# SyncE's order in the tail of a fused tokenizer, state-space mixer and expert kernel: pad stores, weight and row loads

## Chip, cores and metric

The kernel runs on one core of a Trainium2 chip. The metric is the time of one execution in microseconds, taken on the device; of several runs the median counts.

## What is computed

64 images of 12 x 224 x 224 are summed over 16 x 16 patches and projected to 192 channels (196 tokens), 128 text tokens are appended (324 tokens), and two residual blocks follow: a mixer and a mixture of experts. The part that matters here is the second one, with 8 routed experts of which each token takes two:

```python
h = h + attn(layernorm(h))
x = layernorm(h)
gates, idx = top_k(softmax(x @ router_w), 2); gates /= gates.sum()
routed = sum_e gate_e * ((silu(x @ w_gate[e]) * (x @ w_up[e])) @ w_down[e])
shared = silu(x @ ws_gate) * (x @ ws_up) @ ws_down
alpha  = sigmoid(x @ sg_w + sg_b)
out = h + alpha * shared + (1 - alpha) * routed
```

## The kernel before

**Main part.** A loop of iterations handles two images (a pair) at a time, 32 pairs (`NP` = 32). Each engine has its steps of one iteration written out by hand as a string (`PE_ORDER`, `DVE_ORDER`, `ACT_ORDER`, `POOL_ORDER`, `SP_ORDER`); a step such as `wts:1@-3` is step `wts`, number 1, for the pair or group three behind the iteration. Engines run their steps in order and meet by semaphores. The shared expert and the mixer are computed from tiles in SBUF. For the routed experts GpSimd scatters each token's normalised row, with its gates and its output row number, into an HBM table `expert_rows` (L759), one region per expert; a small HBM table `block_table` says where each full block of 432 rows of one expert lies.

**Blocks.** A block is 432 rows of one expert. Three blocks make a group (`NG` = 30 groups, 90 full blocks, `LAST_FULL` = 90), worked on in the loop beside the pairs; 14 more (`TAIL_BLOCKS`) follow after the loop, when each expert's leftover is known. Block n's steps: its table entry (`load_table`, L517), its rows (`load_rows` L528, in the tail `tail_rows_load` L568), its weights of 1.15 MB into one of three buffers `wb` (`load_weights` L536, in the tail `tail_weights_load` L576), transposes, gate and up products (five matmuls for each of three parts, `block_up`), silu and multiplication, the down product (`block_down`), scaling into `y` (`block_scale`, L987, two buffers), and four indirect additions of `y` to the output rows in HBM by GpSimd (L779, in the tail L816), one after the other. An addition reads and writes output rows, so those of a block wait until those of the block before have landed (`s_add`, 64 a block); scaling block n waits until block n-2's have landed. In the tail TensorE makes the gate and up products of block t+1 before the down product of block t.

**Pads.** Behind the last row of each expert's region eight stores of 432 dummy rows each (`store_pads`, L583, HBM to HBM, 331 KB) fill what a partly filled block would read. They need the final row counts (`s_padu`, L1395). Before the change SyncE issues them in the last group's iteration, after rows 0 to 2 and weights 0 of that group.

**SyncE's order at the end.** Store of pair 31's first image, table of the last group (after the block table's entries have landed), weights of block 87, rows of 87 to 89 (after the last pair's scatters have landed), the eight pad stores, store of pair 31's second image, weights of 88 and 89 (each when the down product of the block three back is done, which frees its buffer), then `first_tail_loads`: table of the 14 last blocks, rows of four of them, and then weights and rows of the tail in turns. Tail weights wait until the down product of the block three back is done and, from the fifth on, until the additions of the block five back have landed.

Of the kernel before, what the change touches and what calls it, by code (L numbers as in the profile page):

```python
# [113 lines left out]
def build(nc, x, txt, cw, ln_g, ln_b, W_in, b_in, W_conv, b_conv, W_xp, b_xp, W_dt, b_dt, W_us, b_us,  # L114
# [37 lines left out]
    with ctx:  # L152
# [336 lines left out]
        def _(sp):  # L489
# [19 lines left out]
            def load_table(j):  # L509
                if j.m is None and j.c == 0:  # L510
                    sp.wait_ge(s_init, 64)
                at = j.at(3)
                if j.m is not None:
                    sp.compute_val(at)
                wait_first(sp, (s_tabd, j.plus(2).at(16, 16)), (s_bgk, j.at(3, -3)))
                src = table[bass.ds(at, 3), :].rearrange("(o a) b -> o (a b)", o=1)
                sp.dma_start(tb[0:1, j.z, :], src.bitcast(U32)).then_inc(s_tb[j.z], 16)  # L517
                sp.dma_start(eb[0:TM, j.z, :], src.broadcast_to([TM, 12])).then_inc(s_tb[j.z], 16)
# [50 lines left out]

            def tail_weights_load(t):  # L570
                sp.wait_ge(s_bdown, LAST_FULL + t - 2)
                if t >= 4:

                    sp.wait_ge(s_add, 64 * (LAST_FULL + t - 4))
                at = sp.value_load(tbt[0:1, 4 * t + 1:4 * t + 2], min_val=0, max_val=(NE - 1) * P)
                sp.dma_start(wb[t % 3][:, :].bitcast(F32), wx[bass.ds(at, P), :]).then_inc(s_wts[t % 3], 16)  # L576

# [7 lines left out]
            def first_tail_loads():  # L585
                sp.wait_ge(s_tabd, 16 * NP)
                sp.wait_ge(s_part_stored, 16)
                load_tail_table()
                for z in range(2):
                    for b in range(2):  # L590
                        sp.wait_ge(s_scat[z][b], 96 * (NP // 2))
                sp.wait_ge(s_tbt, 32)
                sp.wait_ge(s_pad, 16 * NE)
                for t in range(4):
                    tail_rows_load(t)

            TEXT_AT = {(0, 11): (Index(None, 0), 0), (0, 13): (Index(None, 0), 1), (1, 5): (Index(None, 1), 0), (1, 7): (Index(None, 1), 1)}
# [2 lines left out]
            def iteration(i):  # L600
                for name, b, c, off in SP_STEPS:
# [22 lines left out]
                    elif not exists(name, q):  # L624
                        continue
                    elif name == "text":
                        if q.m is None and q.c < 2:
                            continue
                        load_text(q, b)
                    elif name == "store":  # L630
                        store(q, b)
                    elif name == "tbl":
                        load_table(q)
                    elif name == "rows":
                        load_rows(q, b)
                    elif name == "wts":
                        load_weights(q, b)
                    else:
                        raise AssertionError(name)
                    if name in ("rows", "wts") and q.c == NG - 1:  # L640
                        group_loads.add((name, b))
                        if {("rows", 0), ("rows", 1), ("rows", 2), ("wts", 0)} <= group_loads and not begun:
                            begun.append(True)
                            store_pads()

            group_loads, begun = set(), []
            for c in range(RING):
                load_chunk(Index(None, 0), c)
            iterations(SP_STEPS, iteration)

            first_tail_loads()

            for t in range(4):
                tail_weights_load(t)
                if t < 3:
                    tail_rows_load(4 + t)
            for t in range(4, TAIL_BLOCKS):
                tail_weights_load(t)
                if t + 3 < TAIL_BLOCKS:
                    tail_rows_load(t + 3)  # L660
            for b in range(2):
                sp.wait_ge(s_out[b], 16 * NP)
            sp.wait_ge(s_add, 64 * (LAST_FULL + TAIL_BLOCKS))
# [1153 lines left out]
```

## Time and profile before

| | us |
|---|---|
| median of 3 runs | 2558.41 (2557.42 to 2559.56) |
| profiled execution | 2549.66 |
| its span | 2547.9 |
| TensorE busy | 2329.7 (91%) |
| VectorE busy | 2179.1 (86%) |
| ScalarE busy | 1389.6 (55%) |
| GpSimd busy | 1407.7 (55%) |

All rows come from one profiled execution; times in them are microseconds from the span's start unless marked ns. PE is the matmul part of TensorE, DVE is VectorE, ACT ScalarE, POOL GpSimd, SPq the queue of SyncE, which only issues transfers. A row of a timeline gives start, duration, engine, line, operation, what it writes and reads, how often, and in brackets the idle time before it and what ended it. PEclk is the granted clock of TensorE as a share of full speed, DMA share the mean busy share of the core's 16 DMA engines. The idle time of an engine off the path costs nothing.

### The profile page before, as it was taken

The page shows a single profiled execution, that of the slowest core. Times are in us where ns is not written, and L with a number is a line of the kernel's source. Part 1 is how long each engine was busy: PE and PEld are TensorE (multiplying, and loading weights), DVE is VectorE, ACT ScalarE, POOL GpSimd, SP SyncE. Part 2 cuts the span into 40 slices and gives each one's busy share as a digit, 9 for nine tenths or more (in the row PEclk, how much of TensorE's full clock was granted, in tenths as well). Part 3 has the DMA queues.
Part 4 walks back from the last instruction along what each step waited for, and adds up shares of the span by engine and source line. Part 5 has one row for each costly group of instructions (what it writes and reads, how often), then busy time and mean ns, then how long its engine had stood idle before and what let it go on. Part 6 is the DMA issues. An engine that isn't in the chain of part 4 may idle for free.

```text
span 2547.9 us, 51309 instructions
## 1 busy us (share of the span) xinstructions
PE 2329.7 (91%) x15666; PEld 2197.1 (86%) x15666; DVE 2179.1 (86%) x7357; ACT 1389.6 (55%) x3371; POOL 1407.7 (55%) x1474
## 2 busy tenths in 40 slices
PE   3488899999999999999999999999999999998673
PEld 2378889999999999999999999999999999997663
DVE  4688999999999999999999999999999999874331
ACT  0455456556656556565556566556665566653432
POOL 2133336555555656665555556566665555666555
PEclk9689999999999999999999999999999999998886
DMA  5455556666666666666666666666666665456661
GB/s 170 145 174 180 166 178 167 177 176 171 168 183 170 171 179 173 179 172 180 176 173 167 177 185 161 176 178 175 176 177 176 176 171 157 96 130 177 170 161 42
DMA packets 348429, 423.82 MB, mean 166 GB/s; under 512 B 59267, under 2 KB 312516, under 8 KB 334716
## 3 DMA queue, kind: packets, MB, share of 16 engines
q1 hardware_dynamic: 256242, 353.63, 43.5%
q0 software_dynamic: 86048, 64.96, 16.4%
q10 hardware_dynamic: 5866, 1.95, 0.4%
q8 instruction: 127, 2.08, 0.3%
q14 instruction: 146, 1.20, 0.1%
HBM read 329.47 MB, written 95.78 MB: 167 GB/s over the span
## 4 chain that ended last, share of the span: by engine, by line
PE 45%; DVE 31%; issue 9%; DMA 6%; POOL 4%; ACT 2%; SPq 1%; ACTq 1%; DVEq 0%; POOLq 0%
PE gu L1522 16%; PE misc L1522 13%; PE acc L1522 12%; DVE pooled L1105 5%; DMA out_dram<-y,idx 4%; DVE conv L1134 3%; DVE hid L1310 3%; DVE res L1316 2%; POOL out_dram L816 2%; PE misc L1544 2%; DMA ring<-in_x_dram 2%; POOL out_dram L779 2%; PE misc L1624 2%; DVE gsc L1239 1%; DVE stats L1115 1%
## 5 line engine op out<-in xcount | busy, mean ns | idle before, releaser
L779 POOL DMA_INDIRECT out_dram<-y,idx x360 | 586.2, 1628 | 181.0 <-issue 107.5
L759 POOL DMA_INDIRECT expert_rows<-xnf,pos x384 | 385.7, 1004 | 175.0 <-issue 114.1
L1522 PE MATMUL acc<-dnw,hid 128*108 128x192 f32 x2304 | 440.7, 330 | 0.0
L1105 DVE TENSOR_REDUCE pooled<-ring 128x28 f32<-128x448 f32 x672 | 396.4, 610 | 45.3 <-DMA ring<-in_x_dram 44.0
L736 POOL TENSOR_TENSOR rstd<-rstd,power 108x3 f32<-108x3 f32 x128 | 142.9, 1116 | 524.4 <-DVE negm L1123 524.4
L1522 PEld LDWEIGHTS acc<-dnw,hid 128*108 128x108 f32 x2304 | 366.9, 174 | 6.1
L1134 DVE SCALAR_TENSOR_TENSOR conv<-xin,taps,conv 128x324 f32<-128x324 f32 x576 | 323.2, 562 | 15.7
L1522 PE MATMUL gu<-mlpA_hi,upA_hi 128*128 128x324 f32 x768 | 284.7, 371 | 0.2
L1522 PE MATMUL misc<-actw,conv 128*108 128x224 f32 x1152 | 243.3, 357 | 8.0 <-ACT conv L913 6.5
L1522 PE MATMUL gu<-mlpC,upC_lo 128*128 128x324 f32 x768 | 240.1, 313 | 0.0
L1522 PE MATMUL gu<-mlpA_hi,upA_lo 128*128 128x324 f32 x768 | 239.3, 312 | 0.0
L1522 PE MATMUL gu<-mlpA_lo,upA_hi 128*128 128x324 f32 x768 | 239.2, 311 | 0.0
L1522 PE MATMUL gu<-mlpC,upC_hi 128*128 128x324 f32 x768 | 239.1, 311 | 0.0
L1522 PE MATMUL gu<-xA_hi,wb 128*128 128x432 f32 x624 | 206.7, 413 | 18.0 <-DMA wb<-expert_weights 13.2
L959 ACT ACTIVATE hid<-gu 128x324 f32<-128x324 f32 x384 | 168.1, 438 | 96.8 <-PE acc L1522 68.5
L1522 PEld LDWEIGHTS misc<-actw,conv 128*108 128x108 f32 x1152 | 197.3, 176 | 25.1 <-issue 5.1
L745 POOL TENSOR_TENSOR h<-h,yz 108x384 f32<-108x384 f32 (+1 forms) x128 | 119.8, 936 | 157.2 <-ACT yz L919 148.4
L1310 DVE TENSOR_TENSOR hid<-gu,hid 128x324 f32<-128x324 f32 x384 | 188.6, 492 | 12.3 <-PE gu L1522 5.3
L987 ACT ACTIVATE y<-acc,gk 108x192 f32<-108x192 f32 x416 | 140.5, 423 | 99.7 <-DMA out_dram<-y,idx 86.3
L1522 PE MATMUL acc<-wb,dA_hi 128*108 128x192 f32 x832 | 158.7, 274 | 38.5 <-ACT y L987 34.3
L1522 PE MATMUL gu<-xC,wb 128*128 128x432 f32 x624 | 176.1, 364 | 0.0
L1522 PEld LDWEIGHTS acc<-wb,dA_hi 128*108 128x108 f32 x832 | 122.3, 186 | 48.4 <-issue 48.1
(304 smaller groups left out, 6254.7 us busy)
## 6 DMA issues: line engine op xcount, KB each, us to landing
ring<-in_x_dram SPq DMA_DIRECT2D x1344, 112.0 KB
wb<-expert_weights SPq DMA_DIRECT2D x104, 1152.0 KB, 6.4
rows<-expert_rows SPq DMA_DIRECT2D x93, 330.8 KB
out_dram<-res SPq DMA_DIRECT2D x64, 243.0 KB
out_dram<-y,idx POOLq DMA_INDIRECT x416
expert_weights<-wb SPq DMA_DIRECT2D x8, 768.0 KB, 8.3
expert_rows<-xnf,pos POOLq DMA_INDIRECT x384
h<-in_txt_dram SPq DMA_DIRECT2D x64, 81.0 KB
```

The source lines that it names most:

```text
L736: pool.tensor_tensor(rstd[0:TM, k, :], rstd[0:TM, k, :], power[0:TM, :], ALU.pow).then_inc(chain_sem, 1)
L745: pool.tensor_tensor(h[0:TM, q.z, b, m, :], h[0:TM, q.z, b, m, :], yz[0:TM, b, m, 0:D], ALU.add)
L759: pool.indirect_dma_start(xs[:, :], bass.IndirectOffsetOnAxis(ap=pos[0:TM, q.z, b, 3 * r + m:3 * r + m + 1], axis=0), xnf[0:TM, q.z, b, m, ...
L779: pool.indirect_dma_start(out_rows, bass.IndirectOffsetOnAxis(ap=idx[0:TM, j.z, n, t:t + 1], axis=0), y[0:TM, p, t, :], None, compute_op=A ...
L816: pool.indirect_dma_start(out_rows, bass.IndirectOffsetOnAxis(ap=idx[0:TM, j.z, n, k:k + 1], axis=0), y[0:TM, (j.z + n) % 2, k, :], None, ...
L959: act.activation(hid[:, u % 3, :], gu[:, 2 * slot_no("gate", u), 0:L], ACT.Silu).then_inc(s_sil, 1)
L987: ins = act.activation(y[0:TM, p, t, :], acc[0:TM, t // 2, D * (t % 2):D * (t % 2 + 1)], ACT.Copy, scale=gk[0:TM, p, 1, t:t + 1])
L1105: dve.tensor_reduce(pooled[:, tile, 2 * G * j:2 * G * (j + 1)], ring[:, c % RING, :].rearrange("p (t k) -> p t k", k=PATCH), AX_X, ALU.add ...
L1134: dve.scalar_tensor_tensor(conv[:, b, e, :], xin[:, e, 2 - j:2 - j + L], taps[:, e, 2 - j:3 - j], conv[:, b, e, :], ALU.mult, ALU.add).the ...
L1310: dve.tensor_tensor(hid[:, u % 3, :], gu[:, 2 * slot_no("gate", u) + 1, 0:L], hid[:, u % 3, :], ALU.mult).then_inc(s_hid, 1)
L1316: ins = dve.scalar_tensor_tensor(res[0:TM, b, m, :], acc[0:TM, m // 2, D * (m % 2):D * (m % 2 + 1)], alpha[0:TM, q.z, b, m:m + 1], hf[0:TM ...
L1522: return nc.tensor.matmul(dst, w, m, start=start, stop=stop)
```

## The change

Three things are reordered on SyncE; no computation changes.

- The eight pad stores are issued ahead of the last group's table load instead of after its rows.
- Weights of the last group's second and third block (88, 89) wait, besides their buffer, until the additions of the block four back have landed; all 14 tail weight loads wait so too (before: only from the fifth on, and five back).
- Only two tail blocks' rows are loaded in `first_tail_loads`, not four; then each step loads the weights of t and the rows of t+2.

```diff
             def tail_weights_load(t):
                 sp.wait_ge(s_bdown, LAST_FULL + t - 2)
-                if t >= 4:
-
-                    sp.wait_ge(s_add, 64 * (LAST_FULL + t - 4))
+
+                sp.wait_ge(s_add, 64 * (LAST_FULL + t - 3))
...
-                for t in range(4):
+                for t in range(2):
                     tail_rows_load(t)
...
                     elif name == "tbl":
+                        if q.c == NG - 1:
+                            store_pads()
                         load_table(q)
                     elif name == "rows":
                         load_rows(q, b)
                     elif name == "wts":
+                        if q.c == NG - 1 and b:
+
+                            sp.wait_ge(s_add, 64 * (LAST_FULL - 3 + b - 3))
                         load_weights(q, b)
...
-                    if name in ("rows", "wts") and q.c == NG - 1:
-                        group_loads.add((name, b))
-                        if {("rows", 0), ("rows", 1), ("rows", 2), ("wts", 0)} <= group_loads and not begun:
-                            begun.append(True)
-                            store_pads()
-
-            group_loads, begun = set(), []
+
...
-            for t in range(4):
+            for t in range(TAIL_BLOCKS):
                 tail_weights_load(t)
-                if t < 3:
-                    tail_rows_load(4 + t)
-            for t in range(4, TAIL_BLOCKS):
-                tail_weights_load(t)
-                if t + 3 < TAIL_BLOCKS:
-                    tail_rows_load(t + 3)
+                if t + 2 < TAIL_BLOCKS:
+                    tail_rows_load(t + 2)
```

## Rows read from the trace of the kernel before

**Rows 1.** Page, part 4: the chain that ended last, share of the span by engine

```profile
PE 45%; DVE 31%; issue 9%; DMA 6%; POOL 4%; ACT 2%; SPq 1%; ACTq 1%; DVEq 0%; POOLq 0%
```

**Rows 2.** Timeline of GpSimd: first addition of blocks 85, 86, 87, 88 and 90

```profile
2331.57 1.58 POOL L779 DMA_INDIRECT out_dram<-y,idx  x1 [6.50 <-ACT y L987]
...
2348.17 1.58 POOL L779 DMA_INDIRECT out_dram<-y,idx  x1 [9.36 <-DMA out_dram<-y,idx]
...
2363.63 1.58 POOL L779 DMA_INDIRECT out_dram<-y,idx  x1 [8.22 <-DMA out_dram<-y,idx]
...
2377.53 1.58 POOL L779 DMA_INDIRECT out_dram<-y,idx  x1 [6.65 <-DMA out_dram<-y,idx]
...
2398.70 1.58 POOL L816 DMA_INDIRECT out_dram<-y,idx  x1 [3.80 <-DMA out_dram<-y,idx]
```

**Rows 3.** Timeline of GpSimd: first addition of blocks 91 and 95

```profile
2409.18 1.58 POOL L816 DMA_INDIRECT out_dram<-y,idx  x1 [3.23 <-issue]
...
2450.14 1.58 POOL L816 DMA_INDIRECT out_dram<-y,idx  x1 [2.60 <-DMA out_dram<-y,idx]
```

**Rows 4.** Timeline of the SyncE queue around the last group

```profile
2302.88 0.38 SPq L507 DMA_DIRECT2D out_dram<-res  x1
2309.38 0.26 SPq L517 DMA_DIRECT2D tb<-block_table  x1
...
2313.00 0.38 SPq L536 DMA_DIRECT2D wb<-expert_weights  x1
2320.99 3.27 SPq L528 DMA_DIRECT2D rows<-expert_rows  x3
2325.25 9.83 SPq L583 DMA_DIRECT2D expert_rows<-expert_rows  x8
...
2336.76 3.49 SPq L536 DMA_DIRECT2D wb<-expert_weights  x2
...
2349.86 4.38 SPq L568 DMA_DIRECT2D ring<-expert_rows  x4
```

**Rows 5.** Timeline of the SyncE queue: the weights of block 95

```profile
2409.05 0.35 SPq L576 DMA_DIRECT2D wb<-expert_weights  x1
```

**Rows 6.** Waits of the SyncE queue from 2300 to 2360 us: total, times, longest

```profile
SPq L517 <- DMA block_table<-ent,slot: 6.0, 1, 6.0
```

**Rows 7.** Windows: length, busy PE PEld DVE ACT POOL, PEclk, DMA share, GB/s

```profile
2307.04:2317.52 10.48, 10.48 (x66) 10.33 (x65) 3.73 (x9) 3.38 (x8) 7.74 (x9) 1.00 0.50 139
...
2329.28:2337.23 7.95, 5.99 (x24) 5.30 (x23) 1.81 (x3) 2.28 (x6) 4.75 (x3) 0.50 0.88 254
2337.23:2347.32 10.09, 5.62 (x37) 5.08 (x37) 4.38 (x12) 4.25 (x10) 1.58 (x1) 0.84 0.94 298
...
2425.09:2428.76 3.67, 2.98 (x15) 2.52 (x14) 0.00 (x0) 0.00 (x0) 1.57 (x1) 1.00 0.77 117
```

**Rows 8.** Issue to landing: weight loads, then loads, scatters and stores of expert_rows

```profile
DMA to landing us min/median/max: 5.0/5.3/8.9
...
DMA to landing us min/median/max: 3.7/4.2/4.9
```

**Rows 9.** Timelines of TensorE, then ScalarE, around blocks 85 to 88

```profile
2325.35 0.95 PE L1624 MATMUL misc<-ident,rows 108*128 108x108 f32 x4 [3.42 <-DMA rows<-expert_rows]
...
2345.82 1.06 PE L1522 MATMUL gu<-xA_hi,wb 128*128 128x432 f32 x2 [4.47 <-DMA wb<-expert_weights]
...
2329.92 1.35 ACT L987 ACTIVATE y<-acc,gk 108x192 f32<-108x192 f32 x4 [2.40 <-PE acc L1522]
...
2339.99 1.35 ACT L987 ACTIVATE y<-acc,gk 108x192 f32<-108x192 f32 x4
...
2352.59 1.35 ACT L987 ACTIVATE y<-acc,gk 108x192 f32<-108x192 f32 x4 [1.52 <-PE acc L1522]
```

**Rows 10.** Timeline of TensorE in the last 14 blocks

```profile
2414.35 0.62 PE L1522 MATMUL gu<-xA_hi,wb 128*128 128x432 f32 x2 [0.25 <-DMA wb<-expert_weights]
...
2420.12 0.65 PE L1522 MATMUL acc<-wb,dA_hi 128*108 128x192 f32 x2 [2.60 <-ACT y L987]
```

## The prediction

> **What bounds the kernel now.** Over the whole span TensorE and VectorE share the chain that ended last [rows 1], but the change touches only SyncE's order from about 2303 us on, so that share says nothing of it. I read next what ends last in that stretch: the timeline of GpSimd, then the queue that issues the loads, then the engines that feed GpSimd.
>
> Numbers of blocks count from 0; blocks 87 to 89 are the last group, 90 to 103 the tail. Each block ends in four indirect additions, and the next block's may start only when these have landed. From block 85 on GpSimd starts each set of additions at 2331.57, 2348.17, 2363.63, 2377.53 us and block 90's at 2398.70 us; the reader is to see the reason in brackets: before 86, 87 and 88 it idled 9.36, 8.22 and 6.65 us for the landing of the last addition [rows 2]. In the tail the same wait is 2.60 us, and the distance is (2450.14 - 2409.18) / 4 = 10.24 us a block [rows 3]. The tail is thus a chain of additions with a floor of 10.24 us; the products are off the path there (TensorE waits 2.60 us for a scaled result that itself waits for a landing [rows 10]). What bounds blocks 85 to 88 is the landing time, not the issue.
>
> Why it is long there: the DMA engines. In the window of block 85's landing they are 0.94 busy, in a landing of the tail 0.77, with 298 against 117 GB/s moved [rows 7]. The queue shows by what: eight pad stores from 2325.25 to 2335.08, two weight loads from 2336.76, four row loads from 2349.86 [rows 4].
>
> **The change part by part.**
>
> *Fewer transfers beside a landing.* Periods of 85 to 86, 86 to 87 and 87 to 88 are 16.60, 15.46 and 13.90 us [rows 2]. If only loads at the start of an issue remain, each falls to 10.24: 6.36 + 5.22 + 3.66 = 15.24 us. From 88 to 90 it takes 21.17 us, 10.6 a block [rows 2]; that I leave. Lower bound of the saving: only the first term, since pads certainly leave it, less what follows; upper: all 15.24.
>
> *Pads moved ahead of the table load.* They need the pad positions, made by VectorE's L1395 in the iteration before, long before SyncE waits for the block table; so the new place adds no wait of its own. SyncE idled 6.0 us for that table [rows 6]; the pads take 9.83 us of its time [rows 4]. The table load (2309.38), with it the weights of block 87 (2313.00), go some 9.83 - 6.0 = 3.8 us later, the latter to about 2317 plus what the table load waits behind pads. Queued behind on SyncE are the rows of 87, which waited for the scatters until 2320.99 [rows 4]; that hides the 3.8 us of issue. It doesn't hide the transfers. The DMA engines were half busy (0.50 over 10.48 us) where the pads now go, and 0.88 busy while the pads ran [rows 7]: about 9.83 x 0.88 = 8.7 us of engine time against 10.48 x 0.50 = 5.2 us free there: a leftover of 3.5 us, less what is free in the 3 us ahead of that window, and block 87's weights now right beside the last scatter. Who waits: TensorE for these rows (3.42 us idle, until 2325.35), behind it in order block 85's down product, its scaling at 2329.92, and block 85's additions at 2331.57 [rows 9, 2]. So a delay d of these rows moves the whole rest. No row shows this arrangement; bounds: 0 (all inside the wait for the scatters) and 9.5 us (a whole weight landing of 5.3 and a pad landing of 4.2 in front [rows 8]). I take 2.5, what is left after that.
>
> *Weights of blocks 88 and 89 wait for additions.* Block 88's (84 landed) no longer stand behind the pads: both conditions hold by about 2330 plus d, against an issue at 2336.76 [rows 4]. It lands before TensorE asks: it idled 4.47 us for it before 2345.82 [rows 9]. The wait would then be for the split of block 88's input, so I count only 2 us of that. It matters: block 87 is scaled at 2352.59 now [rows 9], and its additions would be due at 2331.57 + 2 x 10.24 = 2352.1; 2 us earlier and done after 1.35 us it is at 2351.9, just in time. Block 86 is scaled by 2339.99 + 1.35 = 2341.34, due at 2341.8: also just in time, nothing to spare. Block 89's weights now wait for block 85's landing, about 2341, landing at 2347 (bound 8.9 us: 2350) [rows 8]; TensorE has the up products of 88 and the down product of 87 to do before it uses them, so they are hidden. Behind that wait stand the tail's table load, its wait and the first row loads, used only from the tail on.
>
> *Two first row loads instead of four, tail weights one block later.* Two loads of 331 KB leave the landing of block 86, but two and the tail's table may fall in it: 1.5 us of cost, between 0 and 5.6 (its present 8.22 less the tail's 2.60 [rows 2, 3]). Rows come now two blocks ahead, still behind the weights of the same step, so hidden.
>
> *The loop that this closes.* The weights of tail block t+1 are asked for when block t-3 has landed, so as block t-2 starts; TensorE makes block t+1's up products before block t's down product. From the present tail: issue 2409.05 to first product 2414.35, 5.3 us; then 5.77 less 2.60 of waiting, 3.2 us, to the down product [rows 5, 10]; at most 4 us from there to the scaling (2325.35 to 2329.92 less the transposes) and 1.35 [rows 9]: 13.9 us, against two periods, 20.5, until block t's additions are due. Spare: 6.6 us; now it is a period more. One more block of the tail has weights beside its issue: 0.3 us, bounded by 0 and 1.
>
> The Trainium skill ("DMA: Bandwidth & Descriptors", Queues, rings and completion order) says that a DMA engine takes turns between queues by whole packets of some 9 to 17 descriptors, not by single descriptors. What this case shows is only that landings lengthen beside loads, 9.36 against 2.60 us of idling [rows 2, 3]; no row shows a turn. By that rule the last scatter would stand behind most of a weight load, near the upper bound of d, and the sum would be that of the second rival.
>
> **Sum.** 15.24 - 2.5 - 1.5 - 0.3 = 10.9, taken as 11 us. The profiled execution took 2549.66 us (span 2547.9): it becomes 2538.7. The median of the runs, 2558.41, is 8.75 us above the profiled one and I carry that difference over: 2547.4 us.
>
> **The rivals.**
>
> *Landings stay long.* If the 8.22 and 6.65 us before blocks 87 and 88 come from something other than loads at the end of an issue, only the pads' part goes: 6.36 - 2.5 = 3.9, time 2554.5. For it: the DMA engines are 0.77 busy even in the tail's landings [rows 7]. Against: those landings take 2.60 with the same loads a few us ahead [rows 3, 5]. 0.11.
>
> *Rows of block 87 come late.* d at its bound of 9.5 (pads, weights and scatters one after another): 15.24 - 9.5 - 1.8 = 3.9, time 2554.5. For it: half-busy engines get eight stores of 331 KB at once [rows 7]. Against: 6.0 us of waiting ahead of the table load [rows 6]. 0.12.
>
> *The weights become the loop's bound, slower.* One mechanism: from issue to scaled result takes longer than two periods. The point is 20.5 us, so a landing of 12 us instead of 5.3; slower over all from 23.0, since (23.0 - 20.5) / 2 x 13 blocks = 16 us eats the gain and 5 more. At 23.5: 19.5 - 11 = 8.5 us, time 2567. For it: the longest landing here is 8.9 us [rows 8] and TensorE's granted clock is 0.50, the 1.2 GHz level, where it has paused for the rows [rows 7, 9], which lengthens products. Against: 8.9 alone gives 17.5, still inside. 0.06.
>
> *It changes nothing that counts,* because other work (products of blocks 86 and 87, which have nothing to spare) sets the same times: gain under 5 us beside the cases above. 0.04.
>
> **How the numbers follow.** Forecast 0.67 (gain 6 to 16), rivals 0.11, 0.12, 0.06, 0.04. Within 0.2%, which is 5.1 us and about what a measurement can tell from no change, lie the two at 3.9 for the most part (0.15) and most of the last; part of them goes over 5.1. Faster 0.75, same 0.18, slower 0.07. The range goes from a gain of 16 (d at nothing, one us more from block 88 to 90) to 2.5 us, which takes in the first two rivals: 2542.4 to 2555.9.
>
> **What would show it.** In the changed kernel's timeline: pad stores begin about 2304 us and the table load about 2314; the rows of 87 are issued at 2321 to 2325; idle before the additions of 86, 87, 88 falls to 3 to 5 us each, their distance to 10.3 to 12; each tail weight load stands at the start of an addition; period of the tail unchanged at 10.2. Wrong if TensorE shows waits for weights of over 3 us in the tail, if additions wait for the scaled result rather than for a landing, or if those of block 85 start after 2336.

## The result

| | before | changed |
|---|---|---|
| median, first comparison | 2557.91 (2556.94 to 2559.56, 4 runs) | 2538.73 (2538.63 to 2542.8, 4 runs) |
| profiled execution | 2549.66 | 2538.63 |
| its span | 2547.9 | 2536.9 |

The ratio is 0.9928, with a 95% interval of 0.9911 to 0.9945. Two later comparisons of the same two kernels gave 0.9954 (0.9940 to 0.9968) and 0.9944 (0.9931 to 0.9958). The kernel is faster, by 19.2 us in the first and 11.9 and 13.7 us in the later ones; 2547.4 was forecast, a gain of 11, with a range of 2542.4 to 2555.9. 2538.73 lies outside that range, the medians of the later comparisons, 2543.26 and 2542.54, just inside it. The profiled execution of the kernel before is none of the four runs beside it, whose lowest is 2556.94; that of the changed kernel is one of its four.

The page of the changed kernel (the span, TensorE's busy time, the chain by engine) hardly differs from the one before:

```profile
span 2536.9 us, 51313 instructions
...
PE 2330.8 (92%) x15666; PEld 2195.9 (87%) x15666; DVE 2180.3 (86%) x7357; ACT 1392.9 (55%) x3371; POOL 1408.6 (56%) x1474
...
PE 45%; DVE 33%; issue 9%; DMA 5%; POOL 3%; ACT 3%; SPq 2%; ACTq 1%; DVEq 0%; POOLq 0%
```

Its timeline of GpSimd, first additions of blocks 84 to 90, against [rows 2] (line 773 is 779 of before, 810 is 816):

```profile
2315.84 1.61 POOL L773 DMA_INDIRECT out_dram<-y,idx  x1 [0.30 <-issue]
...
2332.89 1.58 POOL L773 DMA_INDIRECT out_dram<-y,idx  x1 [9.51 <-ACT y L981]
...
2343.16 1.58 POOL L773 DMA_INDIRECT out_dram<-y,idx  x1 [3.03 <-ACT y L981]
...
2354.39 1.58 POOL L773 DMA_INDIRECT out_dram<-y,idx  x1 [3.75 <-DMA out_dram<-y,idx]
...
2364.58 1.58 POOL L773 DMA_INDIRECT out_dram<-y,idx  x1 [2.95 <-DMA out_dram<-y,idx]
...
2374.78 1.58 POOL L773 DMA_INDIRECT out_dram<-y,idx  x1 [2.95 <-DMA out_dram<-y,idx]
...
2385.18 1.58 POOL L810 DMA_INDIRECT out_dram<-y,idx  x1 [3.06 <-DMA out_dram<-y,idx]
```

The idle before blocks 86, 87 and 88, 9.36, 8.22 and 6.65 us in [rows 2], is now 3.03, 3.75 and 2.95. The distance from block 84's to block 85's first addition has grown (2332.89 - 2315.84 = 17.05).

SyncE's queue, against [rows 4]:

```profile
2302.67 10.24 SPq L582 DMA_DIRECT2D expert_rows<-expert_rows  x8
2313.02 0.40 SPq L517 DMA_DIRECT2D tb<-block_table  x1
...
2318.91 0.38 SPq L536 DMA_DIRECT2D wb<-expert_weights  x1
2320.21 3.19 SPq L528 DMA_DIRECT2D rows<-expert_rows  x3
...
2332.17 11.17 SPq L536 DMA_DIRECT2D wb<-expert_weights  x2
...
2349.72 1.75 SPq L568 DMA_DIRECT2D ring<-expert_rows  x2
2354.49 0.37 SPq L575 DMA_DIRECT2D wb<-expert_weights  x1
...
2364.72 0.37 SPq L575 DMA_DIRECT2D wb<-expert_weights  x1
```

The pads run where SyncE was idle, and from 2354 us each weight load stands at the start of a block's additions (2354.49 beside 2354.39, 2364.72 beside 2364.58). The chain of waits, in order of time, tells what replaced the wait for the scatters:

```profile
2313.47 4.48 DMA eb<-block_table
...
2320.21 6.32 DMA rows<-expert_rows
...
2326.66 0.95 PE misc L1618 x4
```

Block 87's table entry lands 4.48 us after its issue behind the pads; its weights go out next and its rows 1.3 us later, landing 6.32 us on. The table load is now on the path, but counted from block 84's first addition the rows are issued only 0.9 us later than before (4.37 against 3.47 us). The larger part of the delay is their landing: from issue to TensorE's start 6.45 us against 4.36, with the DMA engines 0.96 busy at 294 GB/s in that time against 0.78 at 161. Three rows of TensorE (releaser in brackets), against [rows 9]:

```profile
2326.66 0.95 PE L1618 MATMUL misc<-ident,rows 108*128 108x108 f32 x4 [6.43 <-DMA rows<-expert_rows]
...
2345.46 0.64 PE L1516 MATMUL gu<-xA_hi,wb 128*128 128x432 f32 x2 [2.58 <-DVE xC L1121]
...
2390.90 1.06 PE L1516 MATMUL gu<-xA_hi,wb 128*128 128x432 f32 x2 [3.25 <-DMA wb<-expert_weights]
```

It waits 6.43 us for block 87's rows (3.42 before), no longer for block 88's weights, and in the tail 3.25 us for weights, which hurts nobody as the next rows of GpSimd's timeline show:

```profile
2416.57 1.58 POOL L810 DMA_INDIRECT out_dram<-y,idx  x1 [2.98 <-DMA out_dram<-y,idx]
...
2465.46 1.58 POOL L810 DMA_INDIRECT out_dram<-y,idx  x1 [5.90 <-issue]
```

In the tail the wait before an addition is 2.98 us; before the change most were 2.8 to 3.0 (the 2.60 of [rows 3] is a low one). One stop of 5.90 us without a releaser stands in the middle of block 97's additions; it was 4.81 us in the kernel before.

### The profile page after: what moved, and what is told of

Same layout as the page of the kernel before. It is cut to its first block, busy times and chain, and to the rows that moved or that the text cites. A ratio compares the mean times of both kernels' runs of the same rounds, so it can differ in the third digit from the quotient of the medians.

```text
span 2536.9 us, 51313 instructions
## 1 busy us (share of the span) xinstructions
PE 2330.8 (92%) x15666; PEld 2195.9 (87%) x15666; DVE 2180.3 (86%) x7357; ACT 1392.9 (55%) x3371; POOL 1408.6 (56%) x1474
## 4 chain that ended last, share of the span: by engine, by line
PE 45%; DVE 33%; issue 9%; DMA 5%; POOL 3%; ACT 3%; SPq 2%; ACTq 1%; DVEq 0%; POOLq 0%
PE gu L1516 16%; PE misc L1516 13%; PE acc L1516 12%; DVE pooled L1099 5%; DVE conv L1128 4%; DVE hid L1304 3%; DMA out_dram<-y,idx 3%; DVE res L1310 2%; POOL out_dram L810 2%; PE misc L1538 2%; DMA ring<-in_x_dram 2%; PE misc L1618 2%; DVE gsc L1233 1%; DVE stats L1109 1%; DVE sc L1175 1%
## 5 line engine op out<-in xcount | busy, mean ns | idle before, releaser
L1516 PE MATMUL gu<-xA_hi,wb 128*128 128x432 f32 x624 | 212.7, 423 | 48.9 <-DMA wb<-expert_weights 41.5
L1516 PE MATMUL gu<-xC,wb 128*128 128x432 f32 x624 | 181.5, 373 | 0.0
L1516 PEld LDWEIGHTS gu<-xA_hi,wb 128*128 128x128 f32 x624 | 112.2, 201 | 55.5 <-issue 46.9
L1516 PE MATMUL acc<-wb,dA_hi 128*108 128x192 f32 x832 | 151.8, 264 | 7.5 <-DVE res L1310 4.3
```

Source lines behind the costliest of these rows:

```text
L1516: return nc.tensor.matmul(dst, w, m, start=start, stop=stop)
```

## The experiments

The whole-kernel times of single executions differ by several us, so next to each median stand distances within one profiled execution: from block 84's first addition to 85's, from 85's to 90's, and from 90's to the last addition. A ratio is to the runs of the kernel before that were made beside that kernel, so ratios compare better across rows than medians do: the medians of before were 2555.12 beside a0, e1 and e2, 2556.95 beside e3, e4b, e5 and e6, 2554.0 beside e4d, e7, e8b and e10, and 2556.22 beside a1 and e11. a0 and a1 are the changed kernel once more. "Period" is the distance between the first additions of two blocks in sequence, "the crowded stretch" the one from block 84's to block 90's.

| kernel | median, us | ratio to before (95%) | 84 to 85 | 85 to 90 | 90 to last |
|---|---|---|---|---|---|
| before | 2557.91 | | 14.05 | 67.13 | 141.14 |
| changed | 2538.73 | 0.9928 (0.9911, 0.9945) | 17.05 | 52.29 | 143.63 |
| a0_after | 2543.26 | 0.9954 (0.9940, 0.9968) | 17.42 | 54.06 | 143.50 |
| a1_after | 2542.54 | 0.9944 (0.9931, 0.9958) | 16.98 | 52.56 | 143.34 |
| e1_pads_only | 2548.67 | 0.9977 (0.9966, 0.9988) | 16.73 | 63.96 | 140.87 |
| e2_waits_only | 2544.42 | 0.9957 (0.9944, 0.9971) | 14.01 | 60.80 | 142.91 |
| e5_tail_as_before | 2548.89 | 0.9963 (0.9948, 0.9978) | 16.80 | 64.12 | 141.53 |
| e6_four_rows | 2546.18 | 0.9954 (0.9939, 0.9970) | 17.12 | 55.89 | 142.10 |
| e7_group_no_wait | 2543.36 | 0.9950 (0.9936, 0.9965) | 17.88 | 53.31 | 142.69 |
| e8b_pads_twice | 2548.66 | 0.9983 (0.9973, 0.9993) | 23.78 | 53.28 | 142.92 |
| e4b_beside_landing | 2534.89 | 0.9910 (0.9889, 0.9931) | 16.50 | 52.77 | 141.46 |
| e4d_mid_issue | 2563.24 | 1.0032 (1.0016, 1.0048) | 16.80 | 52.97 | 166.61 |
| e3_pads_before_store | 2541.94 | 0.9943 (0.9924, 0.9962) | 15.84 | 53.02 | 142.36 |
| e10_pads_and_table_early | 2540.85 | 0.9944 (0.9932, 0.9956) | 16.87 | 53.52 | 142.71 |
| e11_one_row_ahead | 2537.97 | 0.9928 (0.9914, 0.9941) | 16.22 | 52.19 | 144.56 |

### Parts of the change: pads alone, waits alone, tail as before, last group without wait

Pads alone (e1): `store_pads()` ahead of `load_table(q)` for the last group, all else as in the kernel before.

> Only the pad stores move ahead of the last group's table load; weights and rows are asked for as before. Theory A (the landings are long because of what is transferred beside them, pads for block 85, weights and rows for 86 and 87): period 85 to 86 falls from 16.6 to about 11 to 12, 86 to 87 and 87 to 88 stay at 13 to 15, block 85's additions start 2 to 3 us later; 3 to 4 us gained against a profile of 2549.66, and 3 to 12 against the runs near 2558. Rival (pads alone are the cause, the loads' order does nothing): as fast as the changed kernel, within 2 us.

Median 2548.67. Periods: 85 to 86 11.48, 86 to 87 13.25, 87 to 88 17.90; block 85 comes 2.7 us later after block 84 (16.73 against 14.05). The first period falls as the theory said and the rival is out: e1 is 5.4 us above a0 on the same chip, pads alone are not the change. The third, 17.90, is longer than the 13 to 15 expected and the 13.90 of before; two weight loads of the tail, 3.6 us apart, and two row loads are issued during block 87's additions.

Waits alone (e2): the changed kernel with the pads back behind the last group's rows.

> The new waits of weights and the two first row loads, with the pad stores at their old place behind the rows of the last group. Theory A: block 85's period stays at 14 to 17 us by the pads, those of 86 and 87 fall to 10.2 to 12; block 85's additions start 3 us earlier than in the changed kernel; gain 8 to 11 us, 3 to 4 less than the whole change. Rival (pads alone): no gain.

Median 2544.42, 10.7 us under before where the changed kernel beside it has 11.9; the intervals of the two ratios overlap, so that the medians don't tell them apart. The profiled execution, 2550.69, was the slowest of the five. First additions of blocks 86 and 88:

```profile
2353.32 1.58 POOL L777 DMA_INDIRECT out_dram<-y,idx  x1 [8.93 <-DMA out_dram<-y,idx]
...
2377.49 1.58 POOL L777 DMA_INDIRECT out_dram<-y,idx  x1 [6.77 <-DMA out_dram<-y,idx]
```

Idle before 86 is 8.93 us, the pads' part; the period 86 to 87 is 10.15, but 87 to 88 is 14.02 (idle 6.77), which the theory had not: there two row loads at 2362.03, weights at 2364.72 and another row load at 2365.87 stand beside one block's additions.

The tail's wait as before, all else changed (e5):

```diff
-                sp.wait_ge(s_add, 64 * (LAST_FULL + t - 3))
+                if t >= 4:
+                    sp.wait_ge(s_add, 64 * (LAST_FULL + t - 4))
```

> The changed kernel with the tail's weights waiting as before (from the fifth on, for the block five back); pads, the last group's waits and the two first row loads as changed. Theory: weights of blocks 90 to 93 come back beside the additions of 86 to 88, whose periods go to 11 to 15 us: 2 to 6 us slower than the changed kernel. Rival (the tail's own wait doesn't matter, the last group's does): same within 1 us. Of the 2.5 us that the stretch from block 90 on takes more than before, this tells whether the wait's shift by a block makes it: then it goes back by about 2.

Median 2548.89, 5.6 us above a0 on the same chip; by the ratios, 0.9963 against 0.9954 and 0.9944, 2 to 5 us slower, with intervals that overlap. From block 85 to 90 it takes 64.12 us against 52.3 to 54.1. SyncE's loads and block 88's first addition:

```profile
2353.10 1.70 SPq L568 DMA_DIRECT2D ring<-expert_rows  x2
2355.78 0.37 SPq L576 DMA_DIRECT2D wb<-expert_weights  x1
...
2360.61 0.37 SPq L576 DMA_DIRECT2D wb<-expert_weights  x1
...
2364.30 0.37 SPq L576 DMA_DIRECT2D wb<-expert_weights  x1
...
2376.78 1.58 POOL L774 DMA_INDIRECT out_dram<-y,idx  x1 [11.25 <-DMA out_dram<-y,idx]
```

Weights of blocks 90, 91 and 92 go out within 9 us, with row loads between, and GpSimd idles 11.25 us before block 88 for block 87's landing; before block 90 it idles 6 us. The stretch from block 90 on goes back by 2.1 us to 141.53 (before 141.14). So in this execution the tail's wait is worth 10 to 12 us between blocks 85 and 90, the largest part of the change, and costs 2 later. It isn't the whole: by the medians e5 keeps 8.1 us of gain without it. The parts overlap, since pads (e2: 60.80 against 52.3 to 54.1) and tail waits lengthen the same landings, and can't be added up.

The last group without its wait (e7; the three lines ahead of `load_weights` taken out):

> The changed kernel without the new wait of the weights of blocks 88 and 89 (the tail's waits and pads as changed). Both weights are then issued as soon as their buffers are free, about 2331 to 2341 us, those of 89 one to two us before block 85's landing instead of after it. Theory (bytes beside a landing): period 85 to 86 of 10.3 to 12, the tail's table and first rows come 1 to 2 us earlier and the period 86 to 87 falls to 10.3 to 12; in sum within 1.5 us of the changed kernel, so that this wait is worth next to nothing. Rival (each of the waits is worth some us): period 85 to 86 of 13 us or more.

Median 2543.36, 85 to 86 in 10.14, 85 to 90 in 53.31 against 52.3 to 54.1. As the theory said, this wait is worth nothing that three runs can measure.

Four rows ahead instead of two (e6):

```diff
-                for t in range(2):
+                for t in range(4):
                     tail_rows_load(t)
...
-                if t + 2 < TAIL_BLOCKS:
-                    tail_rows_load(t + 2)
+                if t + 4 < TAIL_BLOCKS:
+                    tail_rows_load(t + 4)
```

> The changed kernel with four tail blocks' rows loaded first, as before, and each step then four ahead. Theory: four row loads of 331 KB instead of two fall beside block 86's landing: period 86 to 87 of 12 to 15 us against 11.2 and 12.8; 1 to 3 us slower there. Against it stands a stop of GpSimd without a releaser in the tail, 4.8 us in the kernels with the old order of rows and 5.9 in those with the new, where a row load is issued just ahead of it: here no row load is left by then, so 4.8 if the row load makes the difference, 5.9 if not.

Median 2546.18. The place was wrong, the size right: 86 to 87 takes 10.24, since the tail's table landed late and the four rows went out at 2356.73 only; 87 to 88 takes 14.62. First addition of block 88, and the second addition of block 97:

```profile
2373.25 1.58 POOL L773 DMA_INDIRECT out_dram<-y,idx  x1 [7.38 <-DMA out_dram<-y,idx]
...
2473.71 1.58 POOL L810 DMA_INDIRECT out_dram<-y,idx  x1 [4.79 <-issue]
```

The idle of 7.38 us is the four rows' price, one block later than expected. The stop is 4.79 us.

### Place or bytes

All loads of a tail step moved against the additions, their number and order unchanged. In the first (e4b), a one-element memset of GpSimd after the fourth addition releases SyncE from block 94 on; in the second (e4d) it stands after the second addition, as the cut shows.

```diff
-                sp.wait_ge(s_add, 64 * (LAST_FULL + t - 3))
+                if t < 4:
+                    sp.wait_ge(s_add, 64 * (LAST_FULL + t - 3))
+                else:
+                    sp.wait_ge(s_initc, 3 + t - 3)
...
                 for k in range(4):
+                    if k == 2:
+                        pool.memset(marks[:, t:t + 1], 0.0).then_inc(s_initc, 1)
                     pool.indirect_dma_start(...)
```

> The changed kernel, but from tail block 4 on weights (and the rows behind them) are asked for when the last addition of the block four back has been issued, told by a one-element memset of GpSimd after it, so about 3 us earlier than its landing and right beside it. Same loads, same order, another phase. Theory (loads lengthen a landing that they run beside): idle before the additions goes from 3.0 to 6 to 8 us and the period from 10.3 to 13 to 15 for some 10 blocks, 30 to 50 us slower. Rival (landings in the crowded stretch were long for another reason): idle stays 3 to 4 us, time within 5 us of the changed kernel (the memsets cost under 0.3 us a block).

The median of two runs is 2534.89, not 30 us slower than the changed kernel. How much of it is gain isn't shown: its profiled execution had the shortest start of all (the last section), 2.5 us shorter than that of the changed kernel, and from block 84 to the last addition it took 210.73 us against 212.9 to 215.0. The weights and the addition after them:

```profile
2413.54 0.35 SPq L579 DMA_DIRECT2D wb<-expert_weights  x1
...
2415.56 1.79 POOL L814 DMA_INDIRECT out_dram<-y,idx  x1 [2.99 <-DMA out_dram<-y,idx]
```

and the landing before it, from the chain of waits:

```profile
2410.95 3.71 DMA out_dram<-y,idx
```

The weights go out 2.0 us ahead of the next addition and the idle stays 2.99. The transfers weren't beside the landing yet: an addition starts 0.9 us after the landing before it (2410.95 + 3.71 = 2414.66), so the issue came only 1.1 us before its end, and from 2412.80 to 2414.70 us the core moved 63 GB/s, in the 1.8 us after that 302. So this run doesn't decide between the two.

> As the run before with the memset, but GpSimd now tells SyncE after the second of the four additions, so from tail block 4 on weights and rows (1.48 MB a block, as before) are issued some 4.5 us into the issue of the additions, and their transfers lie right beside the landing of the fourth. The run before issued them 2 us ahead of the landing's end and moved nothing. Phase theory (a landing is lengthened by what is still in the DMA engines' queues when the last addition is issued): idle before the additions 5 to 8 us, period 12.5 to 15, 20 to 45 us slower. Volume theory (only more bytes in a period than fit in it lengthen it; 1.5 MB fit, 2.2 to 5 MB in the runs with old waits or four rows don't): period stays 10.2 to 10.6.

A weight load of SyncE, then the first additions of blocks 92 and 93:

```profile
2419.74 0.35 SPq L579 DMA_DIRECT2D wb<-expert_weights  x1
...
2415.27 1.58 POOL L816 DMA_INDIRECT out_dram<-y,idx  x1 [5.84 <-DMA out_dram<-y,idx]
...
2428.52 1.58 POOL L816 DMA_INDIRECT out_dram<-y,idx  x1 [6.00 <-DMA out_dram<-y,idx]
```

and the landing between the two blocks' additions:

```profile
2420.94 6.68 DMA out_dram<-y,idx
```

Issued 4.5 us into the additions (2415.27 to 2419.74), the same 1.48 MB lengthen each wait to 5.8 to 6.0 us and the period to 13.1; 90 to last goes from 143.6 to 166.6, the median to 2563.24, slower than before. With the bytes unchanged, the place alone costs 2.8 us a block: the landing of the fourth addition takes 6.68 us from its issue where it took 3.71. That loads beside a landing lengthen it is shown by this run.

### Bytes in one window

The changed kernel with the pads ahead of the last pair's first result store, and the tail's table ahead of its second (e10).

> A version that should beat the change: pad stores ahead of the last pair's first result store (worth 1.2 us in its own run: 15.84 against 17.05 and 17.42), and the tail's table loaded ahead of the last pair's second result store, so that the first two row loads follow block 89's weights at once, beside the issue of block 86's additions, and not 6 us later beside their landing. Expected: period 86 to 87 falls from 11.2 to 12.8 to 10.2 to 10.6, from block 84's to block 90's additions 67.5 to 69 us against 69.3 and 71.5; 2 to 3 us faster than the changed kernel, 2539 to 2541. Rival (the rows lengthen the landing wherever they stand): no gain beyond the 1.2.

```profile
2347.33 1.58 POOL L777 DMA_INDIRECT out_dram<-y,idx  x1 [2.99 <-DMA out_dram<-y,idx]
...
2359.93 1.58 POOL L777 DMA_INDIRECT out_dram<-y,idx  x1 [5.32 <-DMA out_dram<-y,idx]
```

The period 86 to 87 is 12.60, no shorter; the median, 2540.85, is in the expected place, but its ratio to before, 0.9944, is that of the changed kernel (0.9954 and 0.9944): no gain over it is shown. The first row loads were issued at 2348.58, 1.25 us after block 86's first addition, right behind block 89's weights (2347.2): 1.15 + 2 x 0.33 = 1.81 MB at the start of a window lengthen its landing, where the tail's 1.48 MB don't. With the same two row loads issued 4.6 to 7.0 us into it the window takes 11.2 to 12.8 us too, in eight executions (changed, a0, a1, e3, e4b, e4d, e7, e8b). In the last kernel (e11) one of the two row loads is taken out of this window (rows one block ahead of the weights, not two):

> The early pads and the early table, and rows asked for one block ahead of the weights instead of two: the window of block 86's additions then holds the weights of 89 and one row load (1.48 MB as in the tail) where it held two row loads (1.81 MB, period 12.6 in the run with the early table). Expected: period 86 to 87 of 10.2 to 10.6, from block 84's additions to the last 209 to 211 us against 213.0 and 215.0 of the changed kernel; 2 to 4 us faster than it. Rival (the first row loads lengthen this landing by their place, not by their bytes): period stays 11.2 to 12.8.

```profile
2345.50 1.58 POOL L777 DMA_INDIRECT out_dram<-y,idx  x1 [3.75 <-DMA out_dram<-y,idx]
...
2355.95 1.58 POOL L777 DMA_INDIRECT out_dram<-y,idx  x1 [2.92 <-DMA out_dram<-y,idx]
```

The idle before block 87 falls from 5.32 to 2.92 us, the period from 12.60 to 10.45. In these two executions it is the bytes; that the second row load also stands later in the window than the first stays untested as a cause. Over all the kernel is at 2537.97 against 2542.54 of the changed one on the same chip, but their intervals overlap and the profile doesn't show that gain: from block 84's first addition to the last it takes 212.97 us, not the 209 to 211 expected, against 212.88 of a1, as it gives back 0.7 us at block 86 and 1.6 at block 100. The profiled executions of the two differ by 2.6 us, and their first 410 us alone by 3.0.

### The delay of block 87's rows

The pads one step further ahead (e3):

> The changed kernel with the pad stores one step further ahead, in front of the last pair's first result store, for which SyncE idled 17 us; the pad rows' places are known at 2296 us. Theory (the delay of block 87's rows, 3.0 to 3.7 us, is pad transfers in front of table, weights and scatters): the rows land 1 to 3 us earlier and the distance from block 84's to block 85's additions falls from 17.1 back to 14 to 15.5; 2 to 3 us faster than the changed kernel. Rival (the delay is SyncE's issue time or the scatters' own): unchanged within 0.5 us, or slower, because the pads now run beside block 83's additions.

Block 84 to 85 takes 15.84 us against 16.98 to 17.42, just above the 14 to 15.5 expected, but the later kernels with the same edit gave 16.87 and 16.22: some 0.8 us on average, not 2 to 3. The rows say why so little:

```profile
2317.58 0.38 SPq L536 DMA_DIRECT2D wb<-expert_weights  x1
2325.27 3.19 SPq L528 DMA_DIRECT2D rows<-expert_rows  x3
...
2328.53 0.95 PE L1618 MATMUL misc<-ident,rows 108*128 108x108 f32 x4 [6.06 <-DMA rows<-expert_rows]
```

The weights now go out together with the last scatter, the rows have landed 3.3 us after their issue, but that issue waits 6.5 us for the scatters and comes 6.4 us after block 84's first addition (2318.91), against 3.5 to 4.2 in the six executions of the kernel before. There the weights had gone out over 7 us ahead of the rows, and both landings were short. So block 87's own weights lengthen either the rows' landing (changed kernel: 6.2 to 7.2 us to TensorE's start, against 3.7 to 4.4) or the scatters' (e3), whichever they stand beside. This is read from the rows; no run moves these weights alone, and in the changed kernel the store of pair 31's second image, 3.2 us behind the rows, can have its share.

The pads doubled (e8b):

> The changed kernel with a second store of the same 331 KB behind each pad store, to a scratch tensor: the pads' transfers doubled, 0.54 us of issue more for each, 4.3 us. Nothing of the result changes. Theory (the 2.5 to 3.5 us by which block 87's rows come late are the pads' transfers in the DMA engines, which are half free there): distance from block 84's to block 85's additions 17.1 plus 6 to 10 us. Rival (issue time of SyncE only): plus 0 to 4.3 us.

```profile
2319.90 0.41 SPq L518 DMA_DIRECT2D tb<-block_table  x1
...
2329.22 3.19 SPq L529 DMA_DIRECT2D rows<-expert_rows  x3
...
2341.27 1.58 POOL L775 DMA_INDIRECT out_dram<-y,idx  x1 [16.51 <-ACT y L983]
```

Block 85's additions come 23.78 us after block 84's (2317.49) instead of 17.05, 6.7 us later. Counted from block 84's first addition, the table load is issued 5.2 us later than in the changed kernel (+2.4 against -2.8), the weights follow it after 8.0 us instead of 5.9, as its landing behind the pads takes longer, and the rows land 0.6 us sooner after their issue. What the rows show is one chain, pads, then table, then weights and rows. The issue of the doubled pads took 16.2 us instead of 10.2, so the 6.7 us are the longer issue (5.2) and the table's slower landing (2.1), less 0.6. And the rows still take 5.8 us to TensorE's start, issued over 9 us behind the last pad and 1.3 us behind the weights: their landing is long without a pad store issued near it.

### How much is the change, how much the execution

> The kernel before, unchanged, for the difference of 8.75 us that lies between its profiled execution (2549.66) and the median of its runs (2558), and that the changed kernel doesn't have (2538.63 profiled, 2538.73 median). Theory A (the crowded landings of blocks 84 to 89 differ between executions): an execution near 2558 shows the extra 8 us in the additions of blocks 85 to 89, with idle before them of over 9.36, 8.22 and 6.65 us, and the start of block 84's additions stays at 2317.5 within 2 us. Theory B (something ahead of the tail, such as the start, differs): the additions of block 84 start 6 to 9 us later and the tail is as it was.

Its profiled execution took 2550.95 and lies low again (median of its runs 2555.04); it couldn't show the excess. The changed kernel beside it (a0), and once more beside other runs (a1):

> The changed kernel, unchanged, beside the others on one chip. Theory A: 2538 to 2540, with idle before the additions of blocks 86 to 90 of 3 to 4 us, as in its first profile, since nothing crowded is left that could differ between executions. Theory B: its runs spread as those of before do, and the ratio of medians is 0.9957 (11 us) and not 0.9928.

> The changed kernel once more, beside runs of the kernel before on the same chip. What is open is the size of the gain: 19.2 us by the medians of the first comparison, 11.9 by the second, 11.0 by the two profiled executions. Theory (single executions differ by up to 7 us in the first 410 us of the span, whatever the kernel, and by some us in crowded landings; a few runs of each can show 8 us more or less): gain of 10 to 14 us and again a spread of 2 to 4 us in the runs. Rival (the first comparison was right): 17 to 20 us.

2543.26 and 2542.54 against 2555.12 and 2556.22: gains of 11.9 and 13.7 us, and within the profile nearly the same stretches as in the first (table). a0's own theory, 2538 to 2540 with idle of 3 to 4 us, missed: 2543.26, with 5.05 us before block 87, and the ratio, 0.9954, is the other theory's. a1 came out as its theory said. Four more profiled executions of the kernel before then gave 2557.86, 2554.22, 2555.98 and 2549.32.

> The kernel before, unchanged, for one more profiled execution. Two of it (2549.66 and 2550.95) lie 4 to 8 us under the median of its runs. Theory A: an execution at 2555 to 2560 has the excess between block 84's additions and block 90's (over 81.2 and 83.3 us, up to 90), where landings are crowded; start as in the others (first result store after 400 us at 400 to 410). Theory B: it has it in the start (that store at 410 to 416) and 81 to 83 us there.

The other three had the same expectation. The first, at 2557.86, in the timeline of GpSimd, blocks 84 to 88 and 90:

```profile
2321.35 1.61 POOL L779 DMA_INDIRECT out_dram<-y,idx  x1 [0.30 <-issue]
...
2335.55 1.58 POOL L779 DMA_INDIRECT out_dram<-y,idx  x1 [6.92 <-ACT y L987]
...
2352.71 1.58 POOL L779 DMA_INDIRECT out_dram<-y,idx  x1 [9.91 <-DMA out_dram<-y,idx]
...
2368.80 1.58 POOL L779 DMA_INDIRECT out_dram<-y,idx  x1 [8.85 <-DMA out_dram<-y,idx]
...
2384.34 1.58 POOL L779 DMA_INDIRECT out_dram<-y,idx  x1 [8.29 <-DMA out_dram<-y,idx]
...
2407.09 1.58 POOL L816 DMA_INDIRECT out_dram<-y,idx  x1 [4.88 <-DMA out_dram<-y,idx]
```

From block 84 to 90 it takes 85.74 us where the profile of the prediction has 81.18; periods 17.16, 16.09, 15.54. The first result store after 400 us stands at

```profile
407.65 0.49 SPq L507 DMA_DIRECT2D out_dram<-res  x1
```

against

```profile
405.45 0.50 SPq L507 DMA_DIRECT2D out_dram<-res  x1
```

The other executions have it between 400.7 and 409.9 us, kernels of either kind mixed; from there to the store near 2010 us all take the same within 1.6 us. From block 84's first addition to the last, the six executions of the kernel before take 222.3, 223.8, 226.7, 225.6, 226.1 and 221.2 us, the three of the changed one 213.0, 215.0 and 212.9. So both theories hold a part: the start differs by up to 9 us between executions (403.7 to 407.7 in the kernel before, 403.2 to 408.1 in the changed one, the ends in variants of it), and the crowded stretch by 5.2 us in the kernel before, by 2.1 in the changed one.

## Why the prediction was right and wrong

**Direction and mechanism: right.** Landings were long because of transfers beside them, and moving these took the idle from 8 us to 3.

**The time: too high by 8.7 us, outside the range.** The sum for the profiled execution was 2538.7 and it took 2538.63. The step that failed is the one after it, "I carry that difference over": the 8.75 us between one profiled execution of the kernel before and the median of three other runs were taken for something that the changed kernel has too, with nothing in the range for the spread of single executions.

What the runs show in its place: in the changed kernel profiled execution and median differ by 0.1, 0.0 and 1.2 us, while single executions of the kernel before range from 2548.05 to 2562.56. The one that I read is 3.3 us under the mean of its six profiled executions (2553.0); 2.0 of these are in the stretch from block 84 on (222.3 against 224.3), whose contention the change removes (213.6 in the mean of three, 10.7 us of gain). The rest of the 8.75 us can't be placed, since no run of the first comparison of the kernel before was traced.

Not all of the miss is this step. The median of before less 11 would have been 0.9 and 2.7 us too high in the two later comparisons, and 8.2 in the first. There the changed kernel ran 4.5 and 3.8 us faster than later, and of the 4.6 and 5.1 us by which its first profiled execution beats the later two, 2.2 and 4.9 are in the first 410 us, which the change doesn't touch; the kernel before ran 1.0 to 3.9 us slower than in later comparisons. Why start and comparison differ so stays open.

**Term by term** (profiled executions):

| term | forecast | measured |
|---|---|---|
| periods 85 to 88 to the tail's, less 1.5 for rows and table | -13.7 | 67.13 to 52.29: -14.8 (85 to 90) |
| later rows of block 87, d | +2.5 | 14.05 to 17.05: +3.0 |
| one more block with weights beside it | +0.3 | 141.14 to 143.63: +2.5 |
| ahead of block 84 | 0 | 2317.52 to 2315.84: -1.7 |
| sum | -10.9 | -11.0 |

That the sum came out to a tenth is partly luck: what lies ahead of block 84 gave 1.7 us that I had not counted, the first term 1.1 more than forecast, the rows and the tail took 0.5 and 2.2 more. The 1.5 us for the first rows were right in kind: periods 85 to 88 lost 14.27 us of the 15.24.

*d.* The size was right, the reasoning not, so this is luck too: I had what is left of the pads' transfers in front of the rows. The rows show two other things. The table lands last (4.48 us from its issue, and the rows stand behind it and the weights in SyncE's order), which makes the rows' issue 0.9 us later; and the rows land 2.1 us slower, beside their own weights, which stood 8 us ahead before and stand 1.3 us ahead now (in the means of three and six executions 0.3 and 2.6 us). "So the new place adds no wait of its own" was wrong in effect: the pads' issue put the table in the scatters' place. The Trainium skill's rule of whole packets ("DMA: Bandwidth & Descriptors", Queues, rings and completion order) would have given d near 9.5 by way of the last scatter; here it is 3.0, and where a weight load does go out with the last scatter (e3, e10, e11) the rows' issue comes some 2 to 3 us later than before. No run shows a turn between queues.

*The waits.* I gave all of them the credit together. The tail's wait has the largest part of it (64.12 to about 53 between blocks 85 and 90), that of blocks 88 and 89 none that was measurable; and the first row loads in block 86's window cost 1 us in one execution and 2.5 in another (11.23 and 12.75 against 10.24), where I had 1.5.

*Blocks 86 and 87 with nothing to spare.* Right: block 86's additions are released by the scaled result (idle 3.03 by ScalarE), block 87 is scaled from 2351.18 on, done 1.9 us ahead. That is one of my marks for a wrong forecast ("if additions wait for the scaled result"), and it cost nothing, as a landing releases the next ones after 2.95 us. Block 88's weights are no longer waited for, and the wait is for the split of its input: 2.58 us in place of 4.47, the 2 us that I had counted.

*The loop of the tail's weights.* Right that it doesn't bind: TensorE waits for weights now, 36.3 us in ten waits from 2400 us on, up to 10.0, and the period stays near 10.2 to 10.3. My mark for a wrong forecast, "waits for weights of over 3 us in the tail", was badly chosen, since a wait of an engine off the path proves nothing. What it missed is the 2.5 us by which the tail is longer: 1.1 is the stop in block 97, the rest up to some tenths a block and goes with the wait; e5, with the tail's wait of before and the stop at 5.62, has 141.53.

**Rivals.** "Landings stay long" fell by the changed kernel's own rows (3.75 and 2.95 us before blocks 87 and 88) and by e5 and e4d. "Rows come late" was right in kind, at 3.0 of 9.5. The slower one didn't occur.

## What to carry to other kernels

Where a chain waits for the landing of small read-and-write transfers, keep large loads out of the time between the last issue and its landing, and release them by that landing; measure how many bytes fit behind it, here 1.5 MB in 10.2 us did and 1.8 MB didn't. Look at loads of one queue too: here the row load went slower with a weight load 1.3 us ahead of it than with 8 us between them. A step moved into an engine's idle time takes the place of the wait that was there: look which request behind it becomes the last. Before a difference between a profiled execution and the median is carried over, look at several executions: contention that a change removes takes its spread away as well.

## What was not expected of the hardware

- A load issued 2.0 us ahead of the next addition (1.1 us before the landing's end) costs nothing (idle 2.99 us), one issued 4.5 us into the issue costs 2.8 us a block.
- One stop of GpSimd at the same instruction in every execution, with no releaser: 4.81 us in the kernel before, 5.90 in the changed, 5.80 with rows one ahead, 4.79 with rows four ahead, where no row load is left at that time, and 4.34 in e4b, where the same loads go out some 2 us earlier. A row load of 331 KB issued beside it goes with 1.1 us more; what the stop itself is, the profile doesn't say.
- A load of 331 KB issued 1.3 us behind a weight load of 1.15 MB reaches TensorE after 6.2 to 7.2 us (changed, a0, a1), one issued over 7 us behind it after 3.7 to 4.4 (the six executions of before).
- The first 410 us of the span differ by up to 9 us between executions (first result store after 400 us at 400.68 to 409.91), and the next 1600 us repeat within 1.6 us.
